# Order of small work on five engines in a graph layer with a routed expert layer behind it

### What is the reference?

```python
deg = maximum((adj != 0).sum(-1), 1)                     # 2048 nodes, 256 features
h = layernorm(x)
pooled = (dinv * (adj + I) * dinv) @ h + h               # dinv = rsqrt(deg)
x = x + relu(pooled @ W + b)
h = layernorm(x)
logits = h @ gate_w.T                                    # 8 experts, one chosen per token
w = softmax(top1(logits))
y = (silu(h @ w1[e].T) * (h @ w3[e].T) * w) @ w2[e].T    # e: the token's expert, 1024 inner
y = y + gelu(h @ sw1.T) @ sw2.T                          # shared expert
x = x + y
```

### What does the change do?

Seven things move, and no arithmetic changes.

- GpSimd: in the units between two quarters the power operation of the softmax weight takes the place of one adjacency low, which comes one pair later; the eighth comes behind the loop.
- VectorE: the first three counts of the next quarter wait until all lows of the present quarter's units are there; the bias additions come one or two counts later.
- ScalarE: in quarters 2 and 3 the standard deviations come ahead of the ninth adjacency tile, and the scaled rows behind the tenth and eleventh.
- VectorE: raw pieces 4 to 7 of expert 0 and the sums of one half go into the middle of the routing arithmetic.
- GpSimd takes two more units' lows, after the last scatter (`DVE_AT` 24 to 26).
- Sync queue: three of eight padding fills stay ahead of raw piece 8, five go ahead of piece 20; ScalarE waits for all fills ahead of the loop of steps.
- Sync queue: the first three reads of sorted rows come behind pieces 13, 14 and 15 in place of 11, 12 and 13.

```diff
-    DVE_AT = 24
+    DVE_AT = 26
     EARLY, MORE = 4, 8
-    FIRST_AT, FIRST_ROWS = EC - 1, 3
+    FIRST_AT, FIRST_ROWS = EC + 1, 3
+    FILLS_AT = 2 * EC - ER
...
-                    if n == MORE:
+                    if n == MORE or n == FILLS_AT:
                         sp.wait_ge(counted, 1)
-                        for a in range(E):
+                        for a in range(FIRST_ROWS) if n == MORE else range(FIRST_ROWS, E):
...
-                        sp.wait_ge(filled, 16 * (E + 1))
+                        sp.wait_ge(filled, 16 * (1 + FIRST_ROWS))
...
                     for j in range(LEAD):
                         shared_lows((q - 1) * 2 * NI + 2 * j, 2)
-                        adj_lows(q + 1, j, j + 1)
-                        if j == AR - 1:
+                        if j < AR - 1:
+                            adj_lows(q + 1, j, j + 1)
+                        elif j == AR - 1:
                             exp_of_z(q - 1)
+                        else:
+                            adj_lows(q + 1, j - 1, j)
+                    adj_lows(q + 1, LEAD - 1, LEAD)
...
             scatter(3, 3, 4)
+            shared_lows(LAST + 24, 2)
...
+                if q > 1:
+                    stds(NQ + q - 1)
                 for j in range(ring(q), NT - 1 if q == 1 else NT):
                     adj_highs(q, j, j + 1)
...
-                    if j == ring(q) + 3:
+                    if q == 1 and j == AR + 3:
                         stds(NQ + q - 1)
-                    if ring(q) + 4 <= j < ring(q) + 6:
+                    if AR + 4 <= j < AR + 6 and q == 1 or LEAD + 1 <= j < LEAD + 3 and q > 1:
                         for i in range(2):
-                            scaled_rows((q - 1) * QT + 2 * (j - ring(q) - 4) + i, NQ + q - 1)
+                            scaled_rows((q - 1) * QT + 2 * (j - (AR + 4 if q == 1 else LEAD + 1)) + i, NQ + q - 1)
...
             hid_highs(0)
+            act.wait_ge(filled, 16 * (1 + E))
...
                 if q == 1:
                     shared_pieces(1, 3)
-                else:
-                    add_bias(q)
                 count_chunks(q, 3, RAW)
                 if q == 1:
                     shared_pieces(3, 5)
+                else:
+                    add_bias(q)
...
                     add_shared(2 * (q - 1))
+                    dve.wait_ge(sh_lo, q * 2 * NI)
                     count_chunks(q + 1, 0, 3)
                     add_shared(2 * (q - 1) + 1)
...
             step(dve.tensor_reduce(ends[:], r_e[:, :, 0:E], AX_X, ALU.add))
+            add_shared(2 * NQ - 3)
+            for c in range(EARLY, MORE):
+                low_chunk(c)
             step(dve.tensor_tensor(r_s[:], per_e(ends[:], STEPS), s_iota[:], ALU.is_le))
...
-            for c in range(EARLY, MORE):
-                low_chunk(c)
-            add_shared(2 * NQ - 3)
             dve.wait_ge(sh_lo, LAST + DVE_AT)
             for m in range(LAST + DVE_AT, NB):
...
+                if m == LAST + DVE_AT:
+                    first_sums(2 * NQ - 2)
                 if m == LAST + DVE_AT + 1:
-                    first_sums(2 * NQ - 2)
-                if m == LAST + DVE_AT + 2:
                     second_sums(2 * NQ - 2)
```

### Where does the old version spend its time?

The page is one execution under the profiler, slowest core; times in us unless marked ns, Lnnn a source line. Parts: engine busy times, 40 slices in busy tenths (PEclk is TensorE's granted clock), DMA queues, the critical chain, the costliest instruction groups (busy, mean ns, idle before and its releaser), DMA issues.

```text
span 474.6 us, 8852 instructions
## 1 busy us (share of the span) xinstructions
PE 445.6 (94%) x2635; PEld 381.7 (80%) x2636; DVE 255.2 (54%) x540; ACT 208.4 (44%) x462; POOL 322.6 (68%) x296
## 2 busy tenths in 40 slices
PE   7889999989999899999898999999999999999992
PEld 6779777878888788888787888888888888888872
DVE  5884979663767455888934433343334334433430
ACT  4777596655456354645442323232323222322330
POOL 3548975897488765779875498885677579883112
PEclk9999999999999899999999999999999999999997
DMA  8555534130440407685665999997898552663000
GB/s 272 205 176 182 159 107 136 55 110 24 134 135 1 134 2 254 228 310 207 195 200 151 377 353 378 339 341 240 305 330 303 184 203 36 75 79 44 2 0 0
DMA packets 39612, 82.61 MB, mean 174 GB/s; under 512 B 5024, under 2 KB 14752, under 8 KB 37536
## 3 DMA queue, kind: packets, MB, share of 16 engines
q1 hardware_dynamic: 27024, 47.60, 30.8%
q0 software_dynamic: 7536, 29.39, 20.2%
q10 hardware_dynamic: 5024, 5.27, 3.6%
HBM read 74.74 MB, written 8.41 MB: 175 GB/s over the span
## 4 chain that ended last, share of the span: by engine, by line
PE 72%; POOL 11%; DVE 6%; ACT 4%; issue 3%; DMA 2%; SPq 1%; POOLq 0%; ACTq 0%; DVEq 0%
PE bank L1486 26%; PE bank L1513 9%; PE bank L1304 9%; PE bank L1514 5%; PE bank L1306 4%; PE bank L1499 4%; POOL gel_lo L490 4%; PE bank L1405 4%; PE bank L1427 3%; PE bank L1262 2%; POOL a_lo L477 2%; POOL ering L520 2%; PE bank L1429 1%; PE bank L1288 1%; POOL sorted_x L554 1%
## 5 line engine op out<-in xcount | busy, mean ns | idle before, releaser
L1486 PE MATMUL bank<-ering,xsT_hi 128*128 x368 | 121.7, 402 | 1.4 <-POOL ering L520 1.4
L477 POOL TENSOR_TENSOR a_lo<-araw,a_hi 128x512 fp32r<-128x512 f32 x48 | 69.9, 1467 | 28.4 <-ACT a_hi L667 27.8
L1220 DVE SCALAR_TENSOR_TENSOR hid<-bank,xs,sil 128x512 f32<-128x512 f32 x46 | 34.5, 751 | 93.9 <-ACT sil L803 93.9
L1486 PEld LDWEIGHTS bank<-ering,xsT_hi 128*128 128x128 f32 x368 | 69.4, 189 | 17.8 <-issue 1.9
L1486 PE MATMUL bank<-ering,xsT_lo 128*128 x184 | 73.0, 396 | 0.0
L1304 PE MATMUL bank<-zz,a_hi 128*128 128x512 f32 x192 | 69.9, 404 | 2.4 <-POOL a_lo L477 2.4
L803 ACT ACTIVATE sil<-bank 128x512 f32<-128x512 f32 x46 | 27.5, 598 | 101.4 <-PE bank L1486 101.4
L520 POOL TENSOR_TENSOR ering<-eraw,ering 128x512 fp32r<-128x512 f32 x40 | 51.4, 1303 | 29.2 <-DMA ering<-in_experts 20.3
L1513 PE MATMUL bank<-ering,hidT_hi 128*128 x184 | 67.5, 407 | 1.2 <-DVE hidT_lo L1228 1.2
L520 POOL TENSOR_TENSOR ering<-eraw_more,ering 128x512 fp32r<-128x512 f32 x48 | 60.6, 1292 | 8.3 <-PE bank L1262 5.1
L625 POOL DMA_INDIRECT out<-y_rows,row_token x23 | 35.8, 1554 | 36.8 <-DVE y_rows L1236 31.4
(11 more groups left out here) (165 smaller groups left out, 931.1 us busy)
## 6 DMA issues: line engine op xcount, KB each, us to landing
araw<-in_adj_t SPq DMA_DIRECT2D x32, 512.0 KB, 4.5
eraw<-in_experts SPq DMA_DIRECT2D x48, 256.0 KB, 4.7
ering<-in_experts POOLq DMA_DIRECT2D x8, 1536.0 KB, 9.3
eraw_more<-in_experts SPq DMA_DIRECT2D x48, 256.0 KB, 5.9
ering<-in_experts POOLq DMA_DIRECT2D x8, 1024.0 KB, 7.1
ering<-in_experts POOLq DMA_DIRECT2D x8, 512.0 KB, 5.2
xs<-sorted_x ACTq DMA_DIRECT2D x20, 129.0 KB, 3.7
sw_raw<-in_sw_t ACTq DMA_DIRECT2D x2, 1024.0 KB, 7.5
```

The source lines that it names most:

```text
L477: pool.tensor_tensor(lo_part(s), araw[:, u // CJ, u % CJ, :], hi_part(s).bitcast(F32), ALU.subtract).then_inc(adj_lo_ok, 1)
L1486: ins = pe.matmul(bank[2 * w + h][:, :], a[:, k, :], ering[:, bass.ds(slot, 1), part, at:at + BANK].rearrange("p a n -> p (a n)"), start=n ...
```

### What were the times without the change?

| what | value |
|---|---|
| time, median of 3 runs | 475.96 us (475.58 to 478.83) |
| profiled execution, its time and its span | 476.37 us, 474.6 us |
| TensorE busy | 445.6 us, 94% |
| GpSimd busy | 322.6 us, 68% |
| VectorE busy | 255.2 us, 54% |
| ScalarE busy | 208.4 us, 44% |
| one count of a chunk on VectorE, mean | 1.43 us (x28) |
| one adjacency low on GpSimd, mean | 1.47 us (x48) |
| three padding fills on the sync queue at 224.62 us | 2.52 us |
| four subtractions of raw pieces on VectorE at 225.87 us | 4.14 us |
| last scatter on GpSimd at 229.01 us, its time in the chain of waits to landing | 4.34 us |

### Did it help?

The edit hardly moved the run time (-0.47%).

Over 20 runs each, the changed kernel took 475.16 us (median; 473.65 to 477.61) and the kernel before 477.22 us (the three runs given ahead are among those). The ratio is 0.9953 with a 95% interval of 0.9937 to 0.997: about 2 us faster, clear of noise.

The account below looks back on a forecast made before the run. TensorE, busy in 94% of the span, was taken to set the end; 1.0 + 1.0 + 0.5 + 1.0 + 0.5 = 4.0 us, less about 0.5, gave 3.5 us: 472.5 us, 8 in 10 between 469.5 and 476.5.

Parts of the forecast that it names:

- gain from the routing: Routing up to step 1: 1.0 us from two units' lows, 0.5 us from expert 1's earlier train, less about 0.5 us.
- first term: Units between quarters: exponential in its own pair, counts after the last unit; 1.0 us in each of two quarters, 0.5 clock.
- unlikely stall of 3 us in each quarter: Standard deviations wait for VectorE's three counts and sums; TensorE stalls some 3 us in each of two quarters: 479 us.
- The exponential: Between two quarters' units: it stands 1.00 us between two gel_lo in the chain of waits; its own pair takes that away.
- The clock: TensorE's granted clock, 0.89 around a quarter's last units: 0.5 us more gain on top of the two quarters' 1.0 us each.
- Second term: Routing: two units' lows go from VectorE, busy until 231 us, to GpSimd, free at 230 us; about 1.0 of 1.6 us.
- Third term: Ahead of expert 1: raw chunks and GpSimd's subtractions come about 1.5 us earlier; 0.5 to 1 us, summed as 0.5.
- The 0.5 us taken off for the later routing arithmetic: Routing: it ends 7 us later, close to the landing of the rows; about 0.5 us subtracted from the gain.

### Why was the prediction right in direction and wrong in size?

Forecast were 472.5 us after 475.96, 3.5 us faster; measured were 475.16 after 477.22 us, 2.1 us faster.

**The main cause of the measured outcome** is the move of three counts on VectorE behind the last unit's low. With that part alone (and the standard deviations and bias additions placed to suit) the kernel took 474.16 against 477.51 us, ratio 0.9917 (0.9888 to 0.9945); the full change without the line that makes VectorE wait ahead of the counts took 477.45 us, ratio 0.9982 (0.9959 to 1.0005). Beside a count, GpSimd's adjacency low took 2.28 us, and about 1.3 us without; behind it TensorE stood 1.8 us in each of the two gaps (the units between two quarters, up to the next quarter's first adjacency product), and in the profiled execution of before TensorE's clock then fell to the lower level in the second gap.

**The step that failed** is the gain from the routing: 1.0 us for two units' lows moved to GpSimd and 0.5 us for an earlier train of expert 1's weights, less 0.5 us for the later arithmetic. That part alone took 479.45 against 477.51 us, ratio 1.0026 (1.0 to 1.0051), so it gave nothing and rather cost; the part between the quarters alone (counts, exponential, standard deviations, bias additions) took 473.94 against 477.18 us, ratio 0.9897 (0.9854 to 0.994), more than the full change. The first term, 2.5 us, came near what its part gave, but not by its own steps: work that was moved was taken for free, the exponential gave nothing, and the clock gave more than was put on it. That these nearly cancelled was luck.

**First term, 2.5 us for the two gaps: right mechanism, half the account.** The gaps themselves gave more than said: 2.7 and 3.2 us in the profiled executions. But the work moved out of them lands at the start of the next quarter, and the prediction booked that only as an unlikely stall of 3 us in each quarter. It came in every run that had the move, at 0.8 to 1.8 us a quarter, since the statistics stand behind the counts, the ninth adjacency tile behind the statistics, and eight lows of GpSimd behind that. Those lows are slower too, with counts and bias additions on VectorE beside them: 14.7 us for the eight in the last quarter, 10.8 us before. Net the gaps and the quarters behind them gave 3.3 us in the profiled execution (107.08 to 103.82 us), a fall of the clock in the second gap of before among it, and 2.2 to 2.3 us with the gap part alone or the counts alone.

**The exponential, whose 1.0 us in the chain of waits the first term also meant to take away: nothing that shows.** Its own pair shortens the gaps by 1.0 and 0.7 us and pushes one adjacency low behind the loop, next to the first count; each quarter is then 0.9 us longer. Without and with it, the two gaps and quarters came to 104.78 and 104.90 us.

**The clock, 0.5 us of the first term: too small.** The mean granted clock of all runs says how much. As an estimate, the time lost to a lower clock is (1 - clock) times the span, as if TensorE set the pace throughout (the lower level at the very end of every execution is in it). These are means over each kernel's runs, in us; the kernel before stands there twice, as it ran beside the experiments:

| kernel | span | clock | lost to the clock, estimate | rest |
|---|---|---|---|---|
| full change | 473.5 | 0.9916 | 4.0 | 469.6 |
| before, beside the next three | 475.9 | 0.9893 | 5.1 | 470.8 |
| gap part alone | 472.9 | 0.9934 | 3.1 | 469.7 |
| full change, VectorE's wait left out | 475.8 | 0.9890 | 5.2 | 470.5 |
| full change, exponential as before | 475.4 | 0.9883 | 5.6 | 469.8 |
| before, beside the next two | 476.2 | 0.9889 | 5.3 | 470.9 |
| counts' part alone | 472.4 | 0.9935 | 3.1 | 469.3 |
| routing part alone | 477.8 | 0.9868 | 6.3 | 471.5 |

By this estimate the parts with the counts moved but no routing part gain about 2 us by the clock and 1.0 to 1.6 us by shorter waits; the full change gains 1.1 and 1.2 us, and the routing part alone loses 1.0 and 0.5 us. With the exponential as before the rest is within 0.3 us of that of the full change, and it is the clock that takes most of that kernel's gain away.

**Second term, 1.0 us for two units' lows on GpSimd: the wait was exchanged.** VectorE's late low, 1.6 us, did go. But now two more raw pieces stand ahead of the read of the first sorted rows, they wait for GpSimd's subtractions of pieces 8 and 9, and GpSimd begins those at 230.75 us, right behind the two units that it was given:

```profile
230.06 0.74 POOL L491 TENSOR_TENSOR gel_lo<-gel,gel_hi 128x256 fp32r<-128x256 f32 x1 [0.42 <-ACT gel_hi L736]
230.75 11.01 POOL L521 TENSOR_TENSOR ering<-eraw,ering 128x512 fp32r<-128x512 f32 x8
242.11 5.04 POOL L521 TENSOR_TENSOR ering<-eraw,ering 128x512 fp32r<-128x512 f32 x4 [0.35 <-DMA eraw<-in_experts]
```

(GpSimd's timeline of the kernel after.) So TensorE stood 1.65 us for the rows. With the reads put back behind pieces 11 to 13 that wait went, but in the profiled execution TensorE waited 1.9 us later on for weights, and the time, 475.66 us, was that of the full change.

**Third term, 0.5 us for an earlier train of expert 1's pieces: it bought nothing.** The pieces did come earlier: the last of the eight lows is done at 247.15 us (the end of the third line above), 3.6 us ahead of step 1 at 250.74. TensorE stood 1.37 us there all the same, as long as before (1.38 us), when the weights were named as the cause. Before, too, those lows were done by about 250.15 us (an estimate: the sixth of nine in 11.22 us from 242.67), 1.5 us ahead of step 1. The name was a mistake of inference. The place is TensorE's first matmul in its loop over the steps, and its idle time there was 1.33 to 1.44 us in all eight profiled executions; what it waits for, no view shows.

**The 0.5 us taken off for the later routing arithmetic** was not what held the rows: with the reads put back, and the arithmetic as late as in the full change, the first read started 1.9 us earlier, counted from the last quarter's sums.

Open are whether the clock fell more often by chance or by the edit in the kernel with the exponential as before (477.67 us, ratio 0.9981, though its gaps and quarters came out no worse in sum) and in the one with the routing part alone, and why the loads of later experts held up the kernel with the earlier row reads only.

### What carries over to other kernels?

When work is moved out of a tight stretch to remove contention, price where it lands too: here the next stretch took back nearly half, in part because the contention came along. A named releaser of a wait is an inference; compare its end with the wait's end, and if it was done more than a microsecond earlier, hastening it buys nothing. Changes to several places should be timed one by one: one part of this one gave the gain, one gave nothing that shows, and one rather cost.

### What did the runs show of the hardware?

Counts on VectorE and subtractions on GpSimd slow each other by most of each other's length: a subtraction of 128x512 took 1.28 us alone and 2.28 us beside two counts, a count 1.23 us at its shortest in the chain of the kernel after and 2.11 us beside a subtraction. The Trainium skill, "SBUF — State Buffer", section "SBUF: two separate sides", says that VectorE and GpSimd share a port pair as an exclusive lock held for a whole instruction, which a VectorE instruction with two SBUF inputs takes against a GpSimd instruction that reads SBUF. These durations agree with it: the count after the first has two SBUF inputs, and the longer times come near the sum of the two.

The clock fell in different places in executions of nearly the same code: at 160 us in the kernel before, in the first 20 us in the kernel after, between 250 and 260 us in four of the six experiments. In the gaps it fell after three of the four idle times of 1.76 to 1.77 us, and in none of the twelve gaps without so long a one (the longest there was 1.24 us). One such fall moved a stretch by 1 to 2 us, as much as most of the edits here, so a single profile's span can't price an edit of that size; the stretches that an edit touches can, where the clock in them is the same.
